# A step pipeline of its own for the dense chunks of a graph layer: six steps without edges, and rows normalised in place

## The edit

The dense chunks get steps of their own, `i`, and `groups_of_steps` says which edge group, if any, lies beside each: 55 steps hold the 49 groups of the first pass, six of them no group. The dense work of a chunk runs one step later than its first matmul in every stage. The second edge pass begins in step 97, the last chunk's. Targets lag by three groups in place of two, and the ring of gathered rows has six places in place of four. Rows of targets are normalised in place in `YE`, which the scatter reads, so `OUTR` and the wait for its old scatters go. The four 128-row parts of a group are contiguous edges, so strided reads go. The count of smaller indices on VectorE goes; ScalarE's count of signs, with half steps in the keys, gives both answers, and `where_from` has more steps. One of a chunk's eight rows per partition is normalised by VectorE in every step; before, only from chunk 49 on.

```diff
-LAG = 2
-S2 = C
+LAG = 3
+EXTRA = 6
+NA = G + EXTRA
+S2 = C - 1
 NXT, NH1, NY, NYN, NLN = 3, 4, 3, 3, 4
-NXG, NSC, NHD, NOUT = 4, 4, 3, 3
+NXG, NSC, NHD, NSCAT = 6, 4, 3, 3
...
+def groups_of_steps():
+
+    steps = []
+    for g in range(G):
+        steps.append(g)
+        if g % (G // EXTRA) == G // EXTRA // 2 and len(steps) - g - 1 < EXTRA:
+            steps.append(None)
+    assert len(steps) == NA
+    return steps
...
+        def group_of(i):
+            return groups[i] if i < NA else i - EXTRA
...
                 d = s - LAG
                 if d >= 0:
+                    if d == 0:
+                        pool.wait_ge(index_in, 32)
...
-                        in_=OUTR[:, g % NOUT, t % Q, :], in_offset=None,
-                        bounds_check=NP - 1, oob_is_err=False).then_inc(scattered[g % NOUT], 16)
-            for k in range(NOUT):
-                pool.wait_ge(scattered[k], 16 * Q * len(range(k, G, NOUT)))
+                        in_=YE[:, t, :], in_offset=None,
...
-                    pe.matmul(to, GEQ[:, g % 2, q::Q], steps_hi[:], start=True, stop=False)
-                    last = pe.matmul(to, GEQ[:, g % 2, q::Q], steps_lo[:], start=False, stop=True)
+                    pe.matmul(to, GEQ[:, g % 2, q * P:(q + 1) * P], steps_hi[:], start=True, stop=False)
+                    last = pe.matmul(to, GEQ[:, g % 2, q * P:(q + 1) * P], steps_lo[:], start=False, stop=True)
...
             pe.wait_ge(look_set, 1)
+            for i in range(S2 + G + 1):
+                e, u = group_of(i), i - S2
+                d = -1 if e is None else e - LAG
+                if i < NA and e is not None:
+                    turn_sources(e)
+                    h1_half(i, 0)
+                    look_up(e, 0)
+                    if i:
+                        c2_half(i - 1, 0)
+                        x_half(i - 1, 0)
+                    message(e)
+                    h1_half(i, 1)
                     if d >= 0:
                         turn_targets(d)
+                    root_of_sources(e)
+                    look_up(e, 1)
+                    if i:
+                        c2_half(i - 1, 1)
                     if d >= 0:
                         root_of_targets(d)
+                    if i:
+                        x_half(i - 1, 1)
+                    turn_rows(e)
...
-                if g >= NOUT:
-                    act.wait_ge(scattered[g % NOUT], 16 * Q * (g // NOUT))
                 for q in range(Q):
-                    last = act.activation(OUTR[:, g % NOUT, q, :], YE[:, g * Q + q, :], ACT.Identity,
-                                          bias=NME[:, g % NLN, q:q + 1], scale=RSE[:, g % NLN, q:q + 1])
+                    row = YE[:, g * Q + q, :]
+                    last = act.activation(row, row, ACT.Identity, bias=NME[:, g % NLN, q:q + 1],
+                                          scale=RSE[:, g % NLN, q:q + 1])
...
-                for i in range(2):
-                    t = g * Q + 2 * j + i
-                    at = i * (BK + 1)
-                    dve.tensor_scalar(junk_v[:, i, :], p_look[:, at:at + BK], srcf[:, t:t + 1], 0.0, ALU.is_le,
-                                      ALU.add, accum_out=n_le[:, t:t + 1])
                 t = g * Q + 2 * j
-                dve.tensor_copy(n_bk[:, t:t + 2], p_look[:, BK:2 * (BK + 1):BK + 1]).then_inc(le_counted, 1)
+                dve.tensor_copy(n_bk[:, t:t + 2], p_look[:, BK:2 * (BK + 1):BK + 1]).then_inc(bk_copied, 1)
...
-                found, last, miss = outf, srcf, n_sg
-                chain(dve.scalar_tensor_tensor(out=found[:], in0=n_le[:], scalar=2.0, in1=n_sg[:], op0=ALU.mult,
-                                               op1=ALU.add))
-                chain(dve.tensor_scalar(found[:], found[:], float(BK), None, ALU.is_gt))
+                found, last, miss, odd = outf, srcf, spare, dstn
+                chain(dve.tensor_copy(odd[:], n_sg[:]))
+                chain(dve.tensor_scalar(odd[:], odd[:], 1, None, ALU.bitwise_and))
+                chain(dve.tensor_copy(found[:], odd[:]))
+                chain(dve.tensor_tensor(n_sg[:], n_sg[:], found[:], ALU.add))
+                chain(dve.tensor_scalar(n_sg[:], n_sg[:], -0.5, float(BK // 2), ALU.mult, ALU.add))
+                at, low, mid = dstb, dstp, dsts
+                chain(dve.tensor_tensor(last[:], n_sg[:], n_bk[:], ALU.add))
+                chain(dve.tensor_tensor(last[:], last[:], found[:], ALU.mult))
+                chain(dve.tensor_copy(at[:], last[:]))
                 chain(dve.tensor_copy(miss[:], aggi[:]))
-                chain(dve.scalar_tensor_tensor(out=last[:], in0=n_le[:], scalar=-1.0, in1=n_bk[:], op0=ALU.add,
-                                               op1=ALU.add))
-                chain(dve.tensor_tensor(last[:], last[:], miss[:], ALU.subtract))
-                chain(dve.tensor_tensor(last[:], last[:], found[:], ALU.mult))
-                dve.tensor_tensor(aggi[:], last[:], miss[:], ALU.add).then_inc(aggi_set, 1)
...
+                e, u = group_of(i), i - S2
+                d = -1 if e is None else e - LAG
+                edges = i < NA and e is not None
+                if 0 <= i - 3 < C:
+                    rstd_of(i - 3)
+                if 0 <= i - 2 < C:
+                    c2_half(i - 2, 1)
+                    y_half(i - 2, 1)
+                    stats_half(i - 2, 1)
+                    mean_var_of(i - 2)
+                if 0 <= i - 1 < C:
+                    h1_half(i - 1, 1)
+                if edges:
+                    counts(e, 0)
+                    scan1(e)
+                if 0 <= i - 3 < C:
+                    normalise(i - 3)
+                if 0 <= i - 1 < C:
+                    c2_half(i - 1, 0)
+                    y_half(i - 1, 0)
+                    stats_half(i - 1, 0)
+                if edges:
+                    if e + 1 < G:
+                        reach(e + 1)
+                    counts(e, 1)
+                if 0 <= d < G:
+                    targets(d)
+                if i < NA:
+                    h1_half(i, 0)
+                if i == 0:
+                    set_rest()
+                if i == NA - 1:
+                    where_from()
...
     def by_group(a):
-        return a.reshape(G, P, Q).transpose(1, 0, 2).reshape(P, G * Q)
+        return a.reshape(G, Q, P).transpose(2, 0, 1).reshape(P, G * Q)
```

More of the change, by code:

```diff
@@ L27 @@
 EPS = 1e-5
-assert C == 2 * G and G % 2 == 1 and HN == GE and EP > E and NP < 1 << 17
+assert BK % 2 == 0 and C == 2 * G and G % 2 == 1 and HN == GE and EP > E and NP < 1 << 17
 ALU = mybir.AluOpType
@@ L90, in build @@
         steps = sb("steps", [P, BK + 1])
-        steps_hi = sb("steps_hi", [P, BK + 1], BF16)
-        steps_lo = sb("steps_lo", [P, BK + 1], BF16)
+        steps_hi = sb("steps_hi", [P, BK + 1], F16)
+        steps_lo = sb("steps_lo", [P, BK + 1], F16)
         runs = sb("runs", [P, BK])
-        junk_v = sb("junk_v", [P, 2, BK])
+        dstnb = sb("dstnb", [P, BK], I32)
+        dstns = sb("dstns", [P, BK], I32)
         junk_a = sb("junk_a", [P, 2, BK])
@@ L147, in h1_bank @@
         def h1_bank(c, h):
-            return p_src if c >= G and h else p_h1
+            return p_src if c >= NA and h else p_h1
         def c2_bank(c, h):
-            return p_row if c >= G and h else p_c2
+            return p_row if c >= NA and h else p_c2
         def x_bank(c, h):
-            return p_dst if c > G and h else p_x
+            return p_dst if c >= NA + LAG - 1 and h else p_x
         def row_bank(g):
-            return (p_row, p_x)[g % 2]
+            return (p_h1, p_src)[g % 2]
         def freed(bank, c, h):
@@ L166, in build @@
         weights_in = sem("weights_in")
+        src_in = sem("src_in")
         index_in = sem("index_in")
         buckets_in = sem("buckets_in")
+        keys_in = sem("keys_in")
         xt_in = sems("xt_in", NXT)
@@ L192, in build @@
         pads_set = sem("pads_set")
+        rest_zeroed = sem("rest_zeroed")
+        rest_set = sem("rest_set")
         ident_set = sem("ident_set")
@@ L371, in _ @@
             load_marks(0, 0)
[L373 to L393, removed]
+            for i in range(S2 + G + 1):
+                e, t = group_of(i), i - S2 + 2
+                if e is not None:
+                    if 1 <= e <= G:
+                        store_root(e - 1)
+                    if e + 1 < G:
+                        load_attributes(e + 1, e + 1)
+                        load_marks(e + 1, e + 1)
+                    if e + 2 < G:
+                        load_sources(e + 2)
+                    if 0 <= e - LAG - 1 < G:
+                        store_z1(e - LAG - 1)
+                    if 1 <= e <= G:
+                        store_rows(e - 1)
+                if i + 2 < C:
+                    load_dense(i + 2)
+                if 0 <= i - NA - 2 < G:
+                    store_agg(i - NA - 2)
+                if 0 <= i - 3 < C:
+                    store_dense(i - 3)
                 if 0 <= t < G:
@@ L398, in _ @@
```

(176 more changed lines are left out.)

131 lines of the change are left out of this document (35 added, 96 removed).

## What the kernel has to compute

```python
def _egnn_conv(x, src, dst, edge_attr, W_msg, W_edge, W_root, b):
    msg = x[src] @ W_msg + edge_attr @ W_edge
    agg = jax.ops.segment_max(msg, dst, num_segments=x.shape[0])
    agg = jnp.where(jnp.isneginf(agg), 0.0, agg)
    return agg + x @ W_root + b

c1 = jax.nn.leaky_relu(_egnn_conv(X,  src, dst, edge_attr, W1_msg, W1_edge, W1_root, b1))
c2 = jax.nn.leaky_relu(_egnn_conv(c1, src, dst, edge_attr, W2_msg, W2_edge, W2_root, b2))
out = layernorm(x + c2)      # over the 96 features
```

## Where the time went without the edit

| what | value |
|---|---|
| median of three runs | 1103.7 us |
| profiled execution | 1108.13 us, span 1106.3 us |
| TensorE (PE) busy | 970.9 us, 88% |
| VectorE (DVE) busy | 967.8 us, 87% |
| ScalarE (ACT) busy | 805.5 us, 73% |
| GpSimd (POOL) busy | 810.2 us, 73% |
| chain that ended last | POOL 31%, issue 27%, DVE 15%, DMA 11%, PE 10% |

### Profiler output for the unedited kernel

One profiled execution on the slowest core, in us unless ns is written; L12 is line 12 of the kernel. 1 busy time (PEld: TensorE's weight loads), 2 busy tenths in 40 slices (PEclk: granted clock), 3 DMA queues, 4 the chain that ended last, 5 costly groups with the idle time before them and its releaser, 6 DMA issues.

```text
span 1106.3 us, 23753 instructions
## 1 busy us (share of the span) xinstructions
PE 970.9 (88%) x5883; PEld 710.6 (64%) x5883; DVE 967.8 (87%) x3762; ACT 805.5 (73%) x2163; POOL 810.2 (73%) x792
## 2 busy tenths in 40 slices
PE   1999999898889989889899999999979999999970
PEld 0566665565556556555666677666668888888860
DVE  5899999888898898879799999999989889998870
ACT  1899998887878888779688888888854455555541
POOL 6777777777777777777657777777725777777775
PEclk9999999999999999989999999999979999999995
DMA  5688888777787787767567777666776667766730
GB/s 152 169 245 242 246 241 234 204 225 216 205 232 202 221 225 217 220 185 209 141 206 212 208 209 211 211 205 215 227 230 174 179 194 199 196 211 190 197 113 25
DMA packets 117977, 222.40 MB, mean 201 GB/s; under 512 B 25968, under 2 KB 46390, under 8 KB 117842
## 3 DMA queue, kind: packets, MB, share of 16 engines
q1 hardware_dynamic: 92754, 184.17, 54.4%
q0 software_dynamic: 25088, 36.72, 14.4%
HBM read 135.65 MB, written 87.00 MB: 201 GB/s over the span
## 4 chain that ended last, share of the span: by engine, by line
POOL 31%; issue 27%; DVE 15%; DMA 11%; PE 10%; ACT 3%; POOLq 1%; SPq 0%; DVEq 0%; ACTq 0%
POOL YE L416 13%; POOL XG L416 10%; POOL out_rows L454 8%; DMA YE<-in_xrows,dsti 6%; DVE ST L862 4%; DVE Y L854 2%; DVE C L845 2%; DMA out_rows<-OUTR,outi 2%; DVE MV L870 2%; PE p_row L504 2%; ACT YN L690 2%; PE p_c L502 1%; PE p_c L501 1%; PE p_src L476 1%; PE p_h L476 1%
## 5 line engine op out<-in xcount | busy, mean ns | idle before, releaser
L690 ACT ACTIVATE YN<-Y,NM,RS 128x96 f32<-128x96 f32 x735 | 283.3, 461 | 12.3 <-DVE NM L879 12.2
L454 POOL DMA_INDIRECT out_rows<-OUTR,outi x196 | 199.8, 1020 | 87.1 <-issue 57.3
L416 POOL DMA_INDIRECT XG<-table,aggi x196 | 203.6, 1039 | 77.3 <-issue 69.4
L416 POOL DMA_INDIRECT YE<-in_xrows,dsti x196 | 204.7, 1044 | 59.7 <-issue 58.8
L416 POOL DMA_INDIRECT XG<-in_xrows,srci x196 | 201.0, 1025 | 62.4 <-issue 55.8
L476 PE MATMUL p_h<-XT,wr 128*96 128x512 f32 x294 | 151.1, 596 | 0.0
L862 DVE BATCH_NORM_STATS2 ST<-Y 128x6 f32<-128x96 f32 x784 | 143.9, 245 | 6.8
L914 DVE TENSOR_TENSOR_SCAN SC<-RUN,SC,p_msg 96x512 f32<-96x512 f32 x96 | 121.3, 1264 | 0.0
L845 DVE TENSOR_TENSOR C<-p_c,C 128x384 f32<-128x384 f32 x147 | 79.8, 543 | 31.4 <-ACT C L669 31.1
L504 PE MATMUL p_c<-wr,H 128*128 128x96 f32 x784 | 106.3, 280 | 0.3 <-DVE H L837 0.3
L837 DVE SCALAR_TENSOR_TENSOR H<-H 96x512 f32<-96x512 f32 x147 | 98.7, 671 | 4.5 <-ACT H L663 4.5
(11 more groups left out here) (131 smaller groups left out, 2412.7 us busy)
## 6 DMA issues: line engine op xcount, KB each, us to landing
XT<-in_xcols SPq DMA_DIRECT2D x98, 384.0 KB
out_rows<-YN SPq DMA_DIRECT2D x98, 384.0 KB
RUN<-same_run SPq DMA_DIRECT2D x98, 192.0 KB
SB<-in_src_flat SPq DMA_DIRECT2D x49, 256.0 KB, 4.5
root_src<-RT SPq DMA_DIRECT2D x49, 192.0 KB
table<-ROW SPq DMA_DIRECT2D x49, 192.0 KB, 3.9
z_dst<-HD SPq DMA_DIRECT2D x49, 192.0 KB, 3.9
agg_src<-XG SPq DMA_DIRECT2D x49, 192.0 KB, 4.1
```

The costliest lines, as they stand in the source:

```text
L416: pool.indirect_dma_start(out=to, out_offset=None, in_=rows, in_offset=bass.IndirectOffsetOnAxis(ap=idx, axis=0), bounds_check=bound, oob_ ...
L454: pool.indirect_dma_start(out=out, out_offset=bass.IndirectOffsetOnAxis(ap=outi[:, t:t + 1], axis=0), in_=OUTR[:, g % NOUT, t % Q, :], in_ ...
L690: last = act.activation(YN[:, c % NYN, r, :], Y[:, c % NY, r, :], ACT.Identity, bias=NM[:, c % NLN, r:r + 1], scale=RS[:, c % NLN, r:r + 1])
```

## Measured

The kernel now needs 1.6% less time.

The changed kernel takes 1084.92 us in the median of four runs (1082.12 to 1086.16), beside 1103.68 us of the kernel before: a ratio of 0.9835, 95% interval 0.9812 to 0.9858, 18.8 us less. The profiled execution took 1084.56 us, its span is 1082.8 us against 1106.3 us.

A forecast was written before the change was run, and what follows sets the result against it. The prediction took GpSimd's indirect transfers to bound the kernel where the change acts. It summed 1103.7 - 27 - 4 + 2 = 1075 us and predicted 1074 us, 8 times in 10 between 1058 and 1093 us.

The forecast's parts named there:

- GpSimd sets the pace: Where the change acts: 392 gathers take about 520 us whatever other engines do; table gathers 281 us, scatters 257 us.
- 27 us from the wait before the first scatter: Between table gathers and scatters: normalised rows lie ready after the last gather, removing about 27 us of GpSimd's wait.
- The six steps just fit beside 520 us: First edge pass: TensorE's 49 steps plus six extra need 511 us, so they fit beside GpSimd's 520 us.
- the longer index arithmetic: Between the two gathering passes: more index work gives back about 2 us.
- a net gain of 2 us: Longer target lag and a single index load at the start save 4 us; longer index arithmetic costs 2 us.
- the longer lag: End of the gathers: the last group's rows are made under remaining gathers; with one starting index load, 4 us saved.
- The strongest way to the other side: First pass: TensorE cannot use its gaps, six steps add 34 us, ending about 1109 us; slower by over 0.5%: 0.07.
- In-place rows: Second edge pass: in-place normalising drops the wait on old scatters, so GpSimd runs through; counted within about 27 us.

## Review

### Why the prediction was right, and 11 us too low

**The main cause, shown.** The kernel became 18.8 us faster because six dense steps were moved beside the first gathering pass. Without them, and with all the rest of the change, it took 1102.83 us, 0.9981 of the time before (0.9962 to 1.0001). GpSimd's scatters wait for the first normalised rows, and these come when the dense chunks are through: the first scatter started at 837.7 us before, at 814.7 us after and at 831.3 us with the rest of the change alone. With 43 chunks left behind the edge steps it started 283 us after their last sign counts, with 49 left 315 us after them. So the six steps took 32 us out of that stretch, and 16 us of them came back because they made the edge stage longer (its last sign counts were copied at 531.8 us, and at 516.0 us without the six). The six steps without the rest of the change were not run, so whether they would bring as much alone is open.

**GpSimd sets the pace: right for a transfer, and only in part for the kernel.** An indirect transfer took 1.01 to 1.06 us in the mean of its group, and 0.3 us of issue, after the change as before it, and the first pass took 519 to 525 us in all five kernels. The Trainium skill, Perfetto Trace Analysis, section "DMA Instruction — SWDGE (GPSIMD)", says that the profile's time of such an instruction is the making of its descriptors and not the moving of the data. The trace agrees: in the kernel before, a gather that held GpSimd for 0.99 us landed its rows 6.4 us after its start. But after the change the chain of work that ended last ran through GpSimd for 2% of the span only (31% before), and through VectorE and TensorE for 60%: first through the edge steps, then through the dense chunks, and at the end in part through the second edge pass.

**27 us from the wait before the first scatter: right in kind, a little too large.** 22.9 us went, 4.1 us stayed, because the second edge pass still hands over its first normalised rows after the last table gather: they came 23.0 us earlier, where some 34 were forecast.

**"The six steps just fit beside 520 us": this is the step that failed.** Their length was foreseen well: from the first copy of sign counts at 18.9 us to the last at 531.8 us are 513 us, and 511 were forecast. But 511 was held against GpSimd's 520 as if both began together and as if nothing stood behind the last step. The first gather started at 3.6 us and the first count ended some 15 us later, and the index arithmetic still stands behind the last step. The last gather of the first pass ended at 524.7 us, the steps at 533.2, the indices at 538.6, and the table gathers began at 539.7. So GpSimd stood 14.9 us between the passes where it had stood 2.95, and 2.8 us of these 12.0 are the longer index arithmetic (5.4 us for 16 orders, 2.6 for 7; 2 were forecast); the forecast had a net gain of 2 us there together with the earlier start, which itself brought 1.3 us (the longer lag was not tried alone). This standstill was a sign of the late steps more than a loss of its own: the last table gather still ended 4.1 us ahead of the first normalised rows. The loss is the 16 us by which the six steps lengthened the edge stage; the forecast had them at nothing.

**Why the steps did not run faster: order, not work.** VectorE lost its counting pass, which the forecast took for slack. But the edge step grew: before, where no gather held it, one took 9.3 us; after, 9.7 us. Its chain of waits ran through TensorE, ScalarE and VectorE, with three normalised rows of ScalarE (1.2 us) ahead of sign counts that all others wait for. With the two turned round, and no work less, most steps took 8.8 to 8.9 us, the last sign counts were copied at 515.8 us, as early as without the six steps, the first scatter came 15.2 us sooner and the kernel took 1071.11 us, 13.8 us less. In that order the six steps did fit, as the forecast had it. The strongest way to the other side was of this kind, orders that wait on each other; it came true in part: the edge stage grew by 16 us and not by 34, and the table gathers started 7.0 us later than before and not 34.

**What the sum had not.** The table gathers took 270.9 us in place of 278.0, though a single one was not shorter (1,063 ns against 1,039): the idle time between them fell. In all three further kernels, which share the longer ring of gathered rows, they took 270 to 271 us. Before, 30 groups had a gap of more than 0.35 us ahead of their first gather, mostly near 0.5 and once 5.6 us; after, one had, of 3.4 us. That the ring of six in place of four did this is likely, but it was not tried alone. The first pass itself was 3.6 us shorter, all of it in the mean time of a gather; what did this was not isolated either, and it saved nothing, since the table gathers then waited for their indices. The 7.1 us were luck: without them the last table gather would have ended some 3 us behind the rows that were ready at 814.7 us, by an estimate from these times.

**In-place rows: no part that the runs show.** The forecast put them beside the 27 us as what lets GpSimd run through. With the ring of three buffers put back the kernel took 1087.37 us, 0.9834 of the time before (0.9798 to 0.9871) against 0.9835: GpSimd waited only 4.4 us in all for rows from the ring. So the 19.2 us for which ScalarE waited on old scatters before are not seen in the time.

### What to carry to other kernels

When one engine works through several passes in order, draw its own timeline and read its longest standstills. Ask of each what it waits for before adding them up: here the standstill between the gathering passes and the one before the scatters both followed the end of the same edge steps, and shortening one alone may only lengthen the other. When work is moved beside such a pass, compare end with end: start offset, length, and what still has to happen behind the last step. And if a step's chain of waits comes back to itself after one period, look first for work in it that nobody in the step waits for, and move it behind.

### What the runs showed that was not expected

Lightening an engine did not shorten a step: VectorE's busy time fell from 967.8 to 926.3 us, and the edge step went from 9.3 to 9.7 us. Turning two orders round on ScalarE changed no engine's busy time by more than 7 us (VectorE 926.3 to 925.1 us) and took 13.8 us off the kernel.

The engine that sets the pace need not be the busiest. In the first pass of the kernel before, between 30 and 520 us, the chain that ended last was GpSimd's gathers (51%), their issue (35%) and their landing (13%); but between 300 and 450 us GpSimd was busy for 115.73 of 150 us, VectorE for 135.25 and TensorE for 135.91. The Trainium skill, Perfetto Trace Analysis, section "Identifying the Most-Contended Engine", takes the engine with the highest occupancy as the one to work on first. That stage differs, and the measurement decides: between two transfers of GpSimd lies 0.3 us that the profile doesn't count as busy, so that it was taken throughout at 115.73 us of 150. After the change the trace agrees with the page: VectorE was the busiest engine (86% of the span) and had the largest share of the chain (37%).
